# Another order of the pieces on the engines in a first transformer layer that runs four images at a time

## The edit

The yields change, so the order of the pieces on GpSimd, VectorE, ScalarE and TensorE changes. Some pieces go to another quarter of their engine's program, which moves them to the slot after or the slot before: the exponentials of the first attention on ScalarE from quarter 1 to 0, three pieces of TensorE from quarter 0 to 1, one on GpSimd from 0 to 1, the copies behind the transposes of the second attention on ScalarE and VectorE from 3 to 2. The instructions of a piece stay as they are. In the order of one slot, by the numbers, the programs of TensorE become:

Here xt are transposes of xn, lat the latent products, cT the transposes of cn, kv keys and values, q0 and q1 the queries, qss the sums of squares, s scores, ta and tb transposes of P, o and o2 the products with values, out and proj the output products, qkv2 those of the second attention; "at" is the tail of the tokens. The diff, cut to its core:

```diff
...
             def quarter_0(it, l):
-                yield 30
+                yield 0
                 need(act, it, l, "xt_done_a")
...
-                yield 40
+                yield 13
                 need(act, it, l, "lat_done")
...
-                yield 46
+                yield 24
                 need(act, it, l, "cT_done")
...
-                yield 47
+                yield 29
                 need(act, it, l, "kv_done")
...
-            def quarter_1(it, l):
-                yield 15
+                yield 69
                 exp_a(it, l, 0)
-                yield 16
+                yield 73
                 exp_a(it, l, 1)
-                yield 17
+                yield 84
                 need(act, it, l, "pt_done_a0")
...
-                yield 25
+                yield 21
+                exp_b(it, l, 1)
+                yield 26
                 exp_b(it, l, 0)
-                yield 34
-                exp_b(it, l, 1)
-                yield 54
+                yield 35
                 need(act, it, l, "pt_done_b0")
...
-                yield 75
+                yield 61
                 exp_b(it, l, 2)
-
-            def quarter_3(it, l):
-                yield 19
+                yield 65
                 need(act, it, l, "pt_done_b2")
...
                 ins.then_inc(s("xt_done_a"), 1)
-                yield 8
+                yield 5
                 need(pe, it, l, "xT_a")
...
-                yield 11
+                yield 30
                 need(pe, it, l, "cn", "kr")
...
-                yield 71
+                yield 85
                 transposes_a(it, l, 0)
-                yield 72
+
+            def quarter_1(it, l):
+                yield 2
                 need(pe, it, l, "PT_a0")
...
-                yield 78
+                yield 7
                 transposes_a(it, l, 1)
-                yield 84
+                yield 10
                 need(pe, it, l, "P_at")
...
-            def quarter_1(it, l):
-                yield 7
+                yield 25
                 need(pe, it, l, "PT_a1", "PT_at")
...
-                yield 20
+                yield 55
                 need(pe, it, l, "xn_b")
...
-                yield 39
+                yield 57
                 need(pe, it, l, "xT_b")
...
-                yield 79
+                yield 83
                 need(pe, it, l, "PTm_b2", "PTr_b2")
...
```

More of the change, by code:

```diff
@@ L449, in quarter_0 @@
             def quarter_0(it, l):
-                yield 10
+                yield 49
                 power(it, l, mv[:, l, :, 1], rstd[:, l], 2, "ln_a", "rstd_a", 1.0, EPS_LN)
-                yield 36
+                yield 54
                 power(it, l, cms[:, l].rearrange("p a b -> p (a b)"), crs[:, l].rearrange("p a b -> p (a b)"), 4, "cms", "crs", 1.0, EPS_RMS)
-                yield 73
+                yield 67
                 power(it, l, kss[:, l], krs[:, l], 4, "kss", "krs", 1.0 / HD, EPS_RMS)
-                yield 81
-                power(it, l, rq[:, l], rq[:, l], 2 * G + 1, "qss", "rq", 1.0, HD * EPS_RMS)
-            def quarter_1(it, l):
-                yield 67
-                power(it, l, mv[:, l, :, 1], rstd[:, l], 2, "ln_b", "rstd_b", 1.0, EPS_LN)
-                yield 82
+            def quarter_1(it, l):
+                yield 44
+                power(it, l, rq[:, l], rq[:, l], 2 * G + 1, "qss", "rq", 1.0, HD * EPS_RMS)
+                yield 64
+                power(it, l, mv[:, l, :, 1], rstd[:, l], 2, "ln_b", "rstd_b", 1.0, EPS_LN)
+                yield 81
                 need(pool, it, l, "q2T")
@@ L470, in quarter_2 @@
             def quarter_2(it, l):
-                yield 70
+                yield 80
                 need(pool, it, l, "xn_b")
@@ L475, in quarter_3 @@
             def quarter_3(it, l):
-                yield 76
+                yield 56
                 power(it, l, mv[:, l, :, 1], rstd[:, l], 2, "ln_c", "rstd_c", 1.0, EPS_LN)
-                yield 83
+                yield 72
                 need(pool, it, l, "zn")
@@ L481, in quarter_3 @@
                 gp.tensor_tensor(t[:, l], z[:, l], consts["lng"][:].unsqueeze(1).broadcast_to([TH, 2, D]), ALU.mult).then_inc(s("t_scaled"), 1)
-                yield 85
+                yield 74
                 need(pool, it, l, "t_scaled")
@@ L558, in quarter_0 @@
             def quarter_0(it, l):
-                yield 0
+                yield 3
                 dve.wait_ge(h_loaded[l], 16 * it + 16)
                 layer_norm(dve, it, l, h, "a")
-                yield 23
+                yield 8
                 normalise(dve, it, l, h, xn, "a", "xn_a")
-                yield 32
+                yield 19
                 need(dve, it, l, "cms")
@@ L571, in quarter_0 @@
                 v_.tensor_tensor(kr1, kr1, kr2[:, l].rearrange("p u (k d) -> p u k d", k=KVH), ALU.add).then_inc(s("kr"), 1)
-                yield 33
+                yield 20
                 need(dve, it, l, "crs")
@@ L575, in quarter_0 @@
                 v_.tensor_tensor(cn[:, l, :, 64:], ps[l][:TH, :, 64:192], crs[:, l, :, 1:2].broadcast_to([TH, 2, 128]), ALU.mult).then_inc(s("cn"), 1)
-                yield 43
+                yield 40
                 need(dve, it, l, "kv_kept", "kr")
@@ L581, in quarter_0 @@
                 v_.tensor_reduce(kss[:, l], ksq[:, l], AX.X, ALU.add).then_inc(s("kss"), 1)
-                yield 45
+                yield 42
                 turn_queries(it, l, 0)
-                yield 49
+                yield 50
                 need(dve, it, l, "krs")
@@ L589, in quarter_0 @@
                 turn_queries(it, l, 1)
-                yield 57
+                yield 59
                 need(dve, it, l, "qss_done")
                 v_.tensor_copy(rq[:, l], ps[l][:, Y, :2 * G + 1]).then_inc(s("qss"), 1)
-                yield 62
+                yield 63
                 max_a(it, l, 0)
-                yield 64
+                yield 68
                 scale_max_a(it, l, 0)
-                yield 66
+                yield 76
                 max_a(it, l, 1)
-                yield 69
+                yield 82
                 scale_max_a(it, l, 1)
             def quarter_1(it, l):
-                yield 3
+                yield 4
                 over_sums(it, l, "a0", 0, G, TM, 0)
-                yield 5
+                yield 11
                 over_sums(it, l, "a1", G, G, TM, G * TM)
-                yield 6
+                yield 14
                 need(dve, it, l, "s_done_at")
@@ L611, in quarter_1 @@
                 v_.tensor_tensor(nb[:, l, H:], nb[:, l, H:], rq[:, l, 2 * G:], ALU.mult).then_inc(s("nb_at"), 1)
-                yield 18
+                yield 16
+                over_sums(it, l, "at", H, 1, T, 0)
+                yield 17
                 need(dve, it, l, "pt_done_a1")
                 v_.tensor_copy(PTm[:, l, G:, :TM], ps[l][:, Y, :].rearrange("p (i n) -> p i n", n=TM)).then_inc(s("PT_a1"), 1)
-                yield 22
-                over_sums(it, l, "at", H, 1, T, 0)
-                yield 27
+                yield 18
                 need(dve, it, l, "pt_done_at")
@@ L620, in quarter_1 @@
                 v_.tensor_copy(PTr[:TR, l, :, :G * TR].rearrange("p k (g n) -> p k g n", n=TR), tail_columns(ps[l][:TR, X, TM:2 * TM])).then_inc(s("PT_at"), 1)
-                yield 35
+                yield 36
                 need(dve, it, l, "out_done")
@@ L626, in quarter_1 @@
                 layer_norm(dve, it, l, h1, "b")
-                yield 38
+                yield 45
                 normalise(dve, it, l, h1, xn, "b", "xn_b")
             def quarter_2(it, l):
-                yield 4
+                yield 6
                 max_b(it, l, 0)
-                yield 28
+                yield 22
                 max_b(it, l, 1)
-                yield 29
+                yield 27
+                over_sums(it, l, "b1", 3, 3, T, 3 * SLOT)
+                yield 31
                 over_sums(it, l, "b0", 0, 3, T, 0)
[L637 to L643, removed]
+                yield 58
                 max_b(it, l, 2)
@@ L648, in quarter_2 @@
                 over_sums(it, l, "b2", 6, 3, T, 0)
-            def quarter_3(it, l):
-                yield 2
+                yield 62
+                need(dve, it, l, "pt_done_b1")
+                v_.tensor_copy(PTm[:, l, 1:6:2, :TM], ps[l][:, Y, :3 * TM].rearrange("p (i n) -> p i n", n=TM))
+                v_.tensor_copy(PTr[:96, l, 1, :TM], ps[l][:96, Y, 3 * TM:]).then_inc(s("PT_b1"), 1)
+                yield 78
                 need(dve, it, l, "pt_done_b2")
@@ L654, in quarter_3 @@
                 v_.tensor_copy(PTr[:, l, :, TM:], ps[l][:, Y, 256:256 + 2 * TR].rearrange("p (o n) -> p o n", n=TR)).then_inc(s("PTr_b2"), 1)
-                yield 48
+            def quarter_3(it, l):
+                yield 23
                 need(dve, it, l, "proj_done", "xmb")
@@ L659, in quarter_3 @@
                 layer_norm(dve, it, l, z, "c")
-                yield 58
+                yield 28
```

(38 more changed lines are left out.)

13 lines of the change are left out of this document (7 added, 6 removed).

## The program it belongs to

```python
c_q, c_kv = _rms(x @ W_DQ, q_ln_w), _rms(x @ W_DKV, kv_ln_w)
q = concat([q_nope, rope(q_rope)])          # 8 heads of 64
k = concat([k_nope, rope(k_rope)])          # 2 heads of 64
q, k = _rms(q, q_head_norm_w), _rms(k, k_head_norm_w)
scores = where(tril, q @ k.T * HD ** -0.5, -inf)
attn_out = softmax(scores) @ v + x @ W_VR   # then @ W_O
...
# second attention, 8 heads of 16, no mask; then a projection and a layer norm
```

## Baseline

| what | value |
|---|---|
| median of three runs | 3852.32 us |
| profiled execution, its own time | 3865.44 us |
| its span | 3863.6 us |
| granted TensorE clock, mean | 0.778 |
| first layer, first load to last layer norm input | 237.6 to about 2270 us |
| busy in the whole span: PE, DVE, ACT, POOL | 66%, 60%, 47%, 42% |

### Profiler output for the unedited kernel

The page is one execution under the profiler, slowest core; times in us unless marked ns, Lnnn a source line. Parts: engine busy times, 40 slices in busy tenths (PEclk is TensorE's granted clock), DMA queues, the critical chain, the costliest instruction groups (busy, mean ns, idle before and its releaser), DMA issues. The chain is left out here.

```text
span 3863.6 us, 61394 instructions
## 1 busy us (share of the span) xinstructions
PE 2543.5 (66%) x18970; PEld 1863.6 (48%) x18970; DVE 2337.3 (60%) x6480; ACT 1818.0 (47%) x6394; POOL 1616.6 (42%) x2683
## 2 busy tenths in 40 slices
PE   4957888888888888888888864296888502333320
PEld 1425556565656566565565644295666402222210
DVE  0016666767666666666666644164667625898981
ACT  0014444444444444444444431154767207988860
POOL 0023333333333333333333324302665276777767
PEclk8968888889888888888888875598899655555555
DMA  9910000000000000000000004222121322222215
GB/s 344 259 29 6 8 8 8 8 8 8 8 8 9 9 8 9 8 8 8 8 8 8 7 18 145 99 64 64 47 57 47 87 76 72 73 69 69 69 46 145
DMA packets 219008, 197.14 MB, mean 51 GB/s; under 512 B 18708, under 2 KB 207880, under 8 KB 214088
## 3 DMA queue, kind: packets, MB, share of 16 engines
q1 hardware_dynamic: 193160, 151.60, 13.7%
q10 hardware_dynamic: 16496, 23.63, 1.7%
q0 software_dynamic: 9088, 18.63, 1.7%
HBM read 130.78 MB, written 65.54 MB: 51 GB/s over the span
## 5 line engine op out<-in xcount | busy, mean ns | idle before, releaser
L1651 ACT ACTIVATE f_pieces<-f_hn,f_shift,f_slope 128x128 f32<-128x128 f32 x1088 | 428.9, 487 | 0.0
L1623 POOL TENSOR_SCALAR f_pieces<-f_hn,f_slope,f_shift 128x128 f32<-128x128 f32 x850 | 378.3, 465 | 0.0
L677 ACT ACTIVATE l_P<-l_ps,l_nb,l_rq 128x128 f32<-128x128 f32 x512 | 226.5, 462 | 187.4 <-DVE l_nb L540 187.4
L445 POOL TENSOR_SCALAR l_crs<-l_cms 71x4 f32<-71x4 f32 x64 | 12.2, 191 | 657.1 <-ACT l_cn L699 657.1
L1703 PE MATMUL f_y_ps<-f_w,f_hs 128*128 128x128 f32 x272 | 69.5, 437 | 322.2 <-DVEq L1807 322.2
L1757 DVE COPY_PREDICATED f_pieces<-f_bits,f_pieces 128x512 f32<-128x512 int32 (+3 forms) x170 | 239.5, 1409 | 19.3 <-DVE f_pieces L1747 7.7
L687 ACT ACTIVATE l_P<-l_ps,l_nb 128x142 f32<-128x142 f32 (+1 forms) x576 | 211.0, 377 | 64.5 <-DVE l_nb L646 37.8
L556 DVE TENSOR_TENSOR l_P<-l_P,l_rsum 128x426 f32<-128x426 f32 (+2 forms) x384 | 224.0, 583 | 13.2
L1703 PEld LDWEIGHTS f_y_ps<-f_w,f_hs 128*128 128x128 f32 x272 | 60.5, 327 | 330.5 <-issue 330.5
L250 PE MATMUL pt_ps<-pt_x,pt_w 112*128 112x512 f32 x336 | 150.0, 607 | 33.2 <-DMA pt_ident<-in_ident 33.2
L445 POOL TENSOR_SCALAR l_rstd<-l_mv 71x2 f32<-71x2 f32 x192 | 36.3, 189 | 319.2 <-DVE l_mv L495 319.2
(11 more groups left out here) (327 smaller groups left out, 7943.4 us busy)
## 6 DMA issues: line engine op xcount, KB each, us to landing
pt_x<-in_x SPq DMA_DIRECT2D x24, 1568.0 KB
f_w<-in_f_w SPq DMA_DIRECT2D x136, 144.5 KB
sorted<-pt_zeros ACTq DMA_DIRECT2D x13, 1024.0 KB, 39.4
f_x<-sorted SPq DMA_DIRECT2D x34, 256.0 KB
y<-f_y SPq DMA_DIRECT2D x34, 256.0 KB
f_x<-sorted SPq DMA_DIRECT2D x80, 64.0 KB
y<-f_y SPq DMA_DIRECT2D x80, 64.0 KB, 1.5
f_w_all<-in_f_w SPq DMA_DIRECT2D x8, 578.0 KB, 7.6
```

Source lines behind the costliest of these rows:

```text
L677: ins = a_(P[:, l, TM * c:TM * c + TM], ps[l][:, k, TM * g:TM * g + TM], ACT.Exp, bias=nb[:, l, c:c + 1], scale=rq[:, l, 2 * g + k:2 * g + ...
L1623: line = lambda dst, src, a, b: gp.tensor_scalar(dst, src, a, b, ALU.mult, ALU.add)
L1651: return a_(dst, src, ACT.Identity, scale=a, bias=b)
```

## A guess before measuring

It took one image's first-quarter chain (26.5 us) plus 4.25 us until the next image to hold the slot; some 3 us saved behind a growing chain gave 0.8 us over some 64 slots, about 50 us: 3795 us, range 3710 to 3862.

## On the chip

New time over old: 0.9303, so faster.

The kernel now takes 3587.25 us (median of four runs, 3575.28 to 3590.78) against 3852.24 us. The ratio is 0.9303, with a 95% interval from 0.9285 to 0.9322: 265 us, or 7.0%, less. The profiled execution has a span of 3588.2 us. All of it comes from the first layer: the last of its 64 images has its transposes of xn at 1949.2 us of the span, and had it at 2226.7 us.

A forecast was written before the change was run, and what follows sets the result against it.

The forecast's parts named there:

- TensorE's idle time bounds what an order can save, some 5 us of a slot: First layer: TensorE is busy about 25.5 us of a 30.78 us slot, so no order saves more than some 5 us.
- One image's chain and what follows it set the slot, and the change takes some 3 us out of what follows: First layer: 26.5 us from xn's transposes to P's first, then 4.25 us to the next image; some 3 us of that goes.
- But the chain itself grows: First quarter of an image: moved pieces, a wait behind xn_b and ScalarE copies lengthen it by about 1.5, 0.6 and 1 us.
- the wait for cn: TensorE ahead of the transposes of cn: 16.1 us in 480, removed because four pieces rather than one cover the trip.
- 1.5 us for the three pieces: TensorE: the three pieces moved behind the next image's transpose of xn now stand inside its chain, adding about 1.5 us.
- 0.6 us ahead of the products behind xn_b: TensorE: the product behind the transpose of xn_b follows it at once and will wait about 0.6 us.
- 1 us for the copies ahead of the exponentials: ScalarE: copies behind the second attention's last transposes now stand ahead of the first exponentials, costing about 1 us.
- Durations from the trace of before: Whole slot: following the pieces by durations the trace shows gives about 30.0 us, 0.8 us saved.
- The way to the other side, ScalarE's copies 1.3 us late in each slot: ScalarE: older exponentials delay copies the chain needs; 1.3 us later gives a 31.3 us slot, about 3885 us; slower: 0.16.

## Looking back

### Why the prediction was wrong

It forecast the right way and a fifth of the size: 3795 us (3710 to 3862) where 3587.25 us was measured, 57 us less where it was 265.

The main cause of the outcome: a slot of the first layer is a ring, one image's chain from its transposes of xn to its first transposes of P, and then what TensorE does until the next image's transposes of xn. The new order takes the second part from 4.8 to 1.0 us while the chain stays at 26 us (26.5 before, 26.0 after, means over 48 slots), so that the slot falls from 31.3 to 27.0 us. What shows it: with the tail's scores, the second transposes of P and the tail's transposes put back ahead of the next image's transposes of xn, and all else left as after the change, the second part was 4.2 us again and the kernel took 3831.4 us. That is 244 of the 265 us. The time at TensorE's lower clock came back in that run too (7.6 us of a slot; 7.9 before, 4.0 after), but only 0.5 us of it lies in the second part, which makes 3.2 of the 3.7 us by which the slot grew. These pieces are no cause by themselves: moved alone in the old order they gave 3860.7 us, nothing, since they then stood in the chain, which grew to 28.0 us (from the latent products to the transposes of cn it took 8.7 us there, 4.7 before). Together with the transposes of cn ahead of the output product and the second attention's product ahead of the transposes of P the kernel took 3730.5 us, and with that attention's inputs moved as well 3662.5 us. The parts don't add up.

Point by point:

- *TensorE's idle time bounds what an order can save, some 5 us of a slot.* The slot lost 4.3 us, so the bound was kept, but the thought behind it was not right: only 2.6 us of that were idle time (5.3 to 2.7 us of a slot), and 1.7 us were busy time (26.0 to 24.3 us) with the same instructions.
- *One image's chain and what follows it set the slot, and the change takes some 3 us out of what follows.* Right in kind, and more in size: 3.8 us.
- *But the chain itself grows.* This is the step that failed. The prediction took off the wait for cn, added 1.5 us for the three pieces that moved in, 0.6 for the wait ahead of the products behind xn_b and 1 us for the copies ahead of the exponentials, and came to a slot of 30.0 us, which leaves a chain of about 28.7. It went from 26.5 to 26.0. Its terms follow, in means over the same 48 slots.
- *1.5 us for the three pieces.* From the transposes of xn to the keys and values it took 8.9 us before and 8.8 after, where 1.5 us more and the wait for cn less, about 1.0, would make 9.4: the pieces added nothing. The tail's scores stand beside the copy of xT (latent products 1.0 us after the transposes of xn, 0.8 with the tail put back), the other two beside the trip for cn: from the latent products to the transposes of cn it took 4.7 us before and 4.6 after, with four pieces between them and not one. The product with values is one of the four; it stood ahead of the latent products, which began 2.4 us after the transposes of xn. The output product, which filled the trip before, now comes behind the transposes of cn (3.1 us from there to the keys and values, 1.8 before). The prediction names neither of these two moves. Where the pieces do not stand beside the trip, the chain is about as long as it expected (28.0 us with the tail alone moved).
- *0.6 us ahead of the products behind xn_b.* That wait is 6.8 us in 480, under 0.4 us a slot, and the stretch in which it lies, from the keys and values to the first scores, went from 10.2 to 9.6 us. TensorE ran at the lower of its two clock levels for 3.2 us of it before and for 0.2 after.
- *1 us for the copies ahead of the exponentials.* This term held: the exponentials began 0.04 us after the scaled maxima before and 0.93 us after, over 0.8 us later in 38 of the 48 slots.
- *Durations from the trace of before.* They were taken from one slot of 30.78 us, where the mean was 31.3, and as if a piece had one duration. Two things that the prediction leaves out change them, a neighbour and the clock.
- The neighbour is GpSimd. Before, it made qbd while VectorE scaled the maxima, an instruction of 128x4 that then took 795 ns in the mean and, the first of each slot, ended together with GpSimd's; the new order has qbd done by then, and it takes 159 ns. With a GpSimd instruction of that size put beside it again, and nothing else changed, it took 976 ns and the kernel 3665.9 us, 79 us more. The new order avoids this price, but along the chain it is no gain on the kernel before: with qbd ahead of the power on GpSimd that makes rq, a factor of the scaling, the scaling begins 3.5 us after the first scores and not 2.9, the copies come on top, and the exponentials begin 4.6 us after the first scores where they began 4.1.
- The clock: by its record, TensorE ran at the lower of its two levels, 1.2 and not 2.4 GHz, for 7.9 us of a slot before and for 4.0 after. A sum over waits does not see that gain. In the old order, with products that nobody reads put into four waits, it was 5.2 us, and the kernel took 3791.6 us, 65 us less. By itself it is not enough: with the tail alone moved it was 4.6 us, and the kernel was no faster (3860.7 us).
- *The way to the other side, ScalarE's copies 1.3 us late in each slot,* did not come about: TensorE waited 12.5 us in 480 for what ScalarE copies before, and 11.2 after.

The copies ahead of the exponentials, in one slot of the kernel after (line 540 is the scaling, 677 the exponentials, 762 and 763 the copies):

```profile
1242.41 0.16 DVE L540 TENSOR_TENSOR l_nb<-l_nb,l_rq 128x4 f32<-128x4 f32 x1
...
1243.81 0.39 ACT L762 ACTIVATE l_PTm<-l_ps 128x256 f32<-128x256 f32 x1 [4.31 <-PE l_ps L808]
...
1244.09 0.26 ACT L763 ACTIVATE l_PTm<-l_ps 128x112 f32<-128x112 f32 x1
1244.24 0.46 ACT L677 ACTIVATE l_P<-l_ps,l_nb,l_rq 128x128 f32<-128x128 f32 x1
```

The maxima are scaled at 1242.57 us, and the exponentials start at 1244.24, behind copies that waited 4.31 us for TensorE's transposes. These 1.67 us are the most of the 48 slots, the least are 0.13.

What stays open: the last 75 us, from 3662.5 to 3587.3 us, were not taken apart. That kernel's chain is 27.4 us, with 9.5 us from the transposes of xn to the keys and values (8.8 after the change) and a wait of TensorE for the second queries ahead of the transposes of k (14.8 us in 480, 0.1 after), but no run isolates either. Nor do the shares of the tail, GpSimd and the clock add up to a whole: they were measured each in another order, and the run that puts the tail back moves the clock with it.

### What to carry to other kernels

Where several images run through engines in order, find the ring: one image's chain and what stands on the engine until the next image can start. Work that moves out of the second part wins only if it lands beside a trip that the chain makes anyway, so count such a piece once; a wait of TensorE that lies on that chain is not sure to be a reserve: work put over the one for cn cut it from 16.1 to 5.6 us in 480 and won nothing here (3870.8 us), in a kernel that also ran longer at the lower clock. Before an order is judged by the durations of one trace, ask which of them were stretched by a neighbour or by the clock: an instruction whose shortest and longest records lie far apart (161 and 1777 ns for the scaling before, 151 and 166 after) is a term of its own. Then look at when the work that it feeds begins, over many slots: the scaling got 636 ns shorter, and the exponentials behind it began later after the scores than before.

### What the runs showed of the hardware

VectorE's product of 128x4 with two inputs in SBUF took 1.78 us where GpSimd had begun an instruction of 1.89 us just ahead of it, and ended 0.02 us after that one; without one it took 0.15 us. The Trainium skill, "SBUF — State Buffer", section "SBUF: two separate sides", says that the port pair these two engines share is an exclusive lock and that the loser fully blocks, for VectorE instructions with two SBUF inputs among others. The trace agrees.

TensorE's clock fell in a layer where it is busy for 83% of a slot before and 90% after, and no wait of it is over 1.9 us before or 0.9 us after. Timeline of the kernel after: the same 16 matmuls of the first scores in two neighbouring slots, at either level:

```profile
1212.80 1.16 PE L870 MATMUL l_ps<-l_kT,l_q 64*128 64x128 f32 x16 [0.32 <-issue]
...
1239.02 2.08 PE L870 MATMUL l_ps<-l_kT,l_q 64*128 64x128 f32 x16 [0.32 <-issue]
```

Less time at the lower level came with shorter waits in the new order, and in the old one with matmuls without use. The Trainium skill, "TensorE: Matmul & The Clock Gate", section "HAM oscillation — how this bites in real kernels", puts the cost of throttled time at half of it; by that the 3.9 us less in a slot are an estimate of 1.9 us of busy time, and the trace has 1.7 (with the tail alone moved in the old order, an estimate of 1.6 us from 3.2, and 1.0 in the trace).
